# Four-layer graph network: the histogram steps of layer 0 placed inside its scatter loop

**Profiler page.** The page is one execution under the profiler, slowest core; times in us unless marked ns, Lnnn a source line. Parts: engine busy times, 40 slices in busy tenths (PEclk is TensorE's granted clock), DMA queues, the critical chain, the costliest instruction groups (busy, mean ns, idle before and its releaser), DMA issues. The chain is left out here.

```text
span 3227.7 us, 49191 instructions
## 1 busy us (share of the span) xinstructions
PE 2131.0 (66%) x10561; PEld 1497.1 (46%) x10561; DVE 2131.4 (66%) x8711; ACT 1683.3 (52%) x4589; POOL 1611.5 (50%) x1511
## 2 busy tenths in 40 slices
PE   3673333637785777877854887887766777773665
PEld 1232331535553665666641333443335666662554
DVE  5698323308885988888866777777736444451999
ACT  2492001217883665565645888888955444440222
POOL 3200556350006888888827555665607777774000
PEclk9896666769995777677766999999988888786999
DMA  2397323429997777878737999999966555542998
GB/s 68 106 362 310 57 38 76 122 33 287 326 327 266 243 244 235 241 245 244 241 73 218 290 286 284 291 291 287 284 166 208 184 184 184 184 151 90 311 315 283
DMA packets 494679, 696.61 MB, mean 216 GB/s; under 512 B 66363, under 2 KB 357398, under 8 KB 485932
## 3 DMA queue, kind: packets, MB, share of 16 engines
q1 hardware_dynamic: 416414, 511.30, 50.3%
q0 software_dynamic: 63360, 130.75, 15.5%
q10 hardware_dynamic: 14736, 52.96, 4.4%
HBM read 394.91 MB, written 327.18 MB: 224 GB/s over the span
## 5 line engine op out<-in xcount | busy, mean ns | idle before, releaser
L262 POOL DMA_INDIRECT xs<-x_d,table_src x400 | 384.7, 962 | 358.8 <-DVE x L1491 132.6
L262 POOL DMA_INDIRECT xs<-n_d,srcI x200 | 245.6, 1228 | 326.7 <-DVEq L1140 270.7
L262 POOL DMA_INDIRECT xd<-n_d,dstI x200 | 230.2, 1151 | 61.0 <-issue 53.3
L262 POOL DMA_INDIRECT xd<-x_d,table_dst x200 | 210.9, 1054 | 65.1 <-issue 64.8
L1705 POOL DMA_INDIRECT r_d<-rd,out_row x200 | 196.7, 983 | 62.3 <-issue 59.2
L1828 PE MATMUL bank<-xs,same 128*128 128x129 f32 x400 | 105.4, 352 | 131.2 <-DVE same L1770 66.4
L1646 PE MATMUL bank<-nmsg,same 128*128 128x128 f32 x400 | 100.0, 333 | 130.1 <-ACT sums L1578 74.1
L1646 PEld LDWEIGHTS bank<-nmsg,same 128*128 128x128 f32 x400 | 61.5, 194 | 267.0 <-ACT sums L1578 206.0
L457 POOL DMA_INDIRECT sum_d<-add,to x40 | 65.2, 1630 | 233.9 <-ACT add L654 223.4
L257 ACT ACTIVATE root<-tmp,eps 128x4 f32<-128x4 f32 (+3 forms) x253 | 76.7, 303 | 191.2 <-DVE tmp L233 190.8
L238 DVE RECIPROCAL rs<-root 128x4 f32<-128x4 f32 (+3 forms) x253 | 52.1, 206 | 185.0 <-ACT root L257 168.1
(11 more groups left out here) (383 smaller groups left out, 7273.2 us busy)
## 6 DMA issues: line engine op xcount, KB each, us to landing
n_d<-T SPq DMA_DIRECT2D x98, 528.0 KB, 3.6
nt<-n_d SPq DMA_DIRECT2D x49, 1056.0 KB, 7.1
r<-r_d SPq DMA_DIRECT2D x98, 520.0 KB, 5.4
bc<-dst_d SPq DMA_DIRECT2D x170, 256.0 KB, 4.7
r_d<-nv SPq DMA_DIRECT2D x49, 528.0 KB, 8.2
v_d<-nv SPq DMA_DIRECT2D x49, 528.0 KB, 7.9
nv<-v_d SPq DMA_DIRECT2D x49, 528.0 KB, 4.2
x_d<-x SPq DMA_DIRECT2D x100, 256.0 KB, 3.2
```

Source lines behind the costliest of these rows:

```text
L262: pool.indirect_dma_start(out=out, out_offset=None, in_=table, in_offset=bass.IndirectOffsetOnAxis(ap=index, axis=0)).then_inc(s, 16)
```

**Starting point.**

| what | value |
|---|---|
| median of three runs | 3224.34 us |
| the profiled execution, its span | 3229.51 us, 3227.7 us |
| granted TensorE clock, mean over the span | 0.826 |
| PE, DVE, ACT, POOL busy over the span | 66%, 66%, 52%, 50% |
| first convolution: first pass over edges | 45 to 153 us |
| 42 histogram steps | 153 to 262 us |
| `finalize` and start of the scatter loop | 262 to 320 us |
| scatter loop | 320 to 506 us |
| second convolution: first pass, scatter loop | 506 to 605 us, 605 to 725 us |

**Reference program.**

```python
def _hconv(x, W, b, src, dst):
    x = x @ W
    ones = jnp.ones(src.shape, x.dtype)
    deg_n = jax.ops.segment_sum(ones, src, num_segments=N_NODES)   # 50000
    deg_e = jax.ops.segment_sum(ones, dst, num_segments=N_HEDGES)  # 10000
    Dinv = jnp.where(deg_n > 0, 1.0 / deg_n, 0.0)
    Binv = jnp.where(deg_e > 0, 1.0 / deg_e, 0.0)
    he = Binv[:, None] * jax.ops.segment_sum(x[src], dst, num_segments=N_HEDGES)
    out = Dinv[:, None] * jax.ops.segment_sum(he[dst], src, num_segments=N_NODES)
    return out + b

h = jnp.maximum(_layernorm(x, axis=-1), 0.0)
x = x + _hconv(relu(_hconv(h, W1, b1, src, dst)), W2, b2, src, dst)   # layer 0
# layer 1: edge attention, layer 2: edge messages, layer 3: degree-normed convolution
```

**Change tried.** With `MORE` = 4, each of the ten iterations of the first scatter loop now holds four histogram steps: two at the head of an iteration and two further on, on VectorE and TensorE; all four at the head on ScalarE. Two steps remain behind the loop. `finalize` and the store of `meta` move behind the loop too. The zeroing DMAs go from SyncE's queue after the first pass to ScalarE's queue at the very start. GpSimd no longer gathers constants in the scatter loop; it gathers them beside the rows of the second convolution's first pass, where VectorE reads them from the landing buffer and keeps one column, `dinv`, for later.

```diff
+MORE = 4
+NTM = (NGE * (1 + MORE) + 2) * G
 # counted_to: max(NH, n * (1 + MORE) + 2), read from the new tile `counted`

 # SyncE
                         lagged(sp, n, load_bc, store_sums)
-                        if conv == 0:
-                            zero_rows = ...
-                            sp.wait_ge(zero_ready, 2)
-                            for k in range(NN // (P * 28)):
-                                sp.dma_start(sum1_d[...], zero_rows[:, 0:28 * D]).then_inc(zeroed, 16)
-                            ...
-                            sp.wait_ge(meta_ready, 1)
-                            sp.dma_start(meta_d..., meta...).then_inc(meta_out, 16)
...
                         bounded(sp, n, load_back)
+                        if conv == 0:
+                            sp.wait_ge(meta_ready, 1)
+                            sp.dma_start(meta_d..., meta...).then_inc(meta_out, 16)

 # GpSimd
                             for j in range(G):
                                 gather(pool, er[:, s, j, :], ...)
+                                if conv == 1:
+                                    gather(pool, ms[:, s, j, :], meta_d, ix[:, s, j:j + 1], ms_in[s])
+                        if conv == 1:
+                            pool.wait_ge(meta_out, 16)
                         bounded(pool, n, gathers)
                         if conv == 0:
                             pool.wait_ge(zeroed, 16 * (NN // (P * 28) + 1))
-                            pool.wait_ge(meta_out, 16)
...
-                            if conv == 0:
-                                nc.gpsimd.tensor_copy(ix[:, s, :], srcI[...]).then_inc(e["mx_ready"], 1)
-                                hold("pool", pool, e["mx_ready"], g + 1)
-                                for j in range(G):
-                                    gather(pool, ms[:, s, j, :], meta_d, ix[:, s, j:j + 1], ms_in[s])
-                                hold("pool", pool, ms_in[s], pre_count(g, s, G))
-                                nc.gpsimd.tensor_copy(ms_all[...], ms[:, s, :, :]).then_inc(ms_ready, 1)
-                                hold("pool", pool, ms_ready, g + 1)
                             pool.wait_ge(e["added"], g * (16 * G) + 16 * G)

 # TensorE
                         bounded(pe, n, sums)
-                        if conv == 0:
-                            bounded_from(pe, n, NH, histogram)
-                            ...
+                        def more_histogram(g, first):
+                            if conv == 0:
+                                for k in range(first, first + MORE // 2):
+                                    histogram(n + g * MORE + k, k % 2)
+
                         def hyperedges(g, s):
+                            more_histogram(g, 0)
...
                             last.then_inc(e["he_ps"], 1)
+                            more_histogram(g, MORE // 2)
...
                         last.then_inc(e["last_ps"], 1)
+                        if conv == 0:
+                            bounded_from(pe, n * (1 + MORE), counted_to, histogram)
...

 # ScalarE
                     act.preload_act_table(ACT.Sqrt)
+                    act.wait_ge(zero_ready, 2)
+                    for k in range(NN // (P * 28)):
+                        act.dma_start(sum1_d[...], zero_rows[:, 0:28 * D]).then_inc(zeroed, 16)
...
-                            bounded_from(act, n, NH, signs)
...
                         def rows_of_edges(g, s):
+                            if conv == 0:
+                                for k in range(MORE):
+                                    signs(n + g * MORE + k, k % 2)
...
                         lagged(act, n, rows_of_edges, additions)
+                        if conv == 0:
+                            bounded_from(act, n * (1 + MORE), counted_to, signs)
...

 # VectorE
                         def first_sums(g, s):
-                            dve.wait_ge(ms_ready, g + 1)
+                            dve.wait_ge(ms_in[s], pre_count(g, s, G))
+                            nc.vector.tensor_copy(dinv[:, bass.ds(g * G, G)], ms[:, s, :, M_DINV])
...
                         bounded(dve, n, masks)
-                            bounded_from(dve, n, NH, histogram)
...
-                            finalize()
                             dve.wait_ge(zeroed, 16 * (NN // (P * 28) + 1))
...
                         def reached(g, s):
+                            more_histogram(g, 0)
...
+                            more_histogram(g, MORE // 2)
                             dve.wait_ge(e["he_ps"], g + 3)
...
+                        if conv == 0:
+                            bounded_from(dve, n * (1 + MORE), counted_to, histogram)
+                            finalize()
```

More of the change, by code:

```diff
@@ L180, in build @@
         low_groups = sb("low_groups", [P, 1], I32)
+        counted = sb("counted", [P, 1], I32)
         high_rows = sb("high_rows", [P, G, P])
@@ L266, in groups_of_low, with groups_counted @@
             return eng.value_load(low_groups[0:1, 0:1], min_val=4, max_val=NGE)
+        def groups_counted(eng):
+            return eng.value_load(counted[0:1, 0:1], min_val=NH, max_val=NGE * (1 + MORE) + 2)
         def pre_count(g, s, dmas):
@@ L279, in build @@
             tmpI = sb("tmpI", [P, NT], I32, c)
-            split = {n: sb("sp_" + n, [P, NTP], F32, c) for n in ("hs", "ls", "hl", "hd", "ld")}
+            split = {n: sb("sp_" + n, [P, NTP if n == "hl" else NTM], F32, c) for n in ("hs", "ls", "hl", "hd", "ld")}
             cnt = sb("cnt", [P, 1], F32, c)
@@ L317, in build @@
             ms = sb("ms", [P, 2, G, 8], F32, c)
-            ms_all = sb("ms_all", [P, NT, 8], F32, c)
+            dinv = sb("dinv", [P, NT], F32, c)
             last_cols = sb("last_cols", [P, 2 * G], F32, c)
@@ L328, in build @@
             ms_in = [sem(f"ms_in{s}") for s in range(2)]
-            ms_ready = sem("ms_ready")
+            hist_ready = sem("hist_ready")
             q = [{n: sem(f"c{conv}_{n}") for n in (
-                "ix_ready", "mx_ready", "stats_link", "mixed", "rooted", "inverted", "scaled", "row_link", "h_ready", "mask_ready",
+                "ix_ready", "stats_link", "mixed", "rooted", "inverted", "scaled", "row_link", "h_ready", "mask_ready",
                 "sums_ps", "sums_in", "across_ps", "across_in", "reach_ready", "he_ps", "count_link", "binv_ready", "he_ready",
@@ L394, in stages @@
                         lagged(sp, n, load_bc, store_sums)
-                        if conv == 0:
-                            zero_rows = combine[:, :, :, :].rearrange("p s k e -> p (s k e)")
-                            sp.wait_ge(zero_ready, 2)
-                            for k in range(NN // (P * 28)):
[L399 to L402, removed]
-                            sp.wait_ge(meta_ready, 1)
-                            sp.dma_start(meta_d.rearrange("(p l) m -> p (l m)", p=NHI),
-                                         meta[:, :, :].rearrange("p l m -> p (l m)")).then_inc(meta_out, 16)
                         for s in range(2):
@@ L418, in stages @@
                         bounded(sp, n, load_back)
+                        if conv == 0:
+                            sp.wait_ge(meta_ready, 1)
+                            sp.dma_start(meta_d.rearrange("(p l) m -> p (l m)", p=NHI),
+                                         meta[:, :, :].rearrange("p l m -> p (l m)")).then_inc(meta_out, 16)
                     stages(0)
@@ L460, in scatter @@
                                                         compute_op=ALU.add).then_inc(e["added"], 16)
-                            if conv == 0:
-                                nc.gpsimd.tensor_copy(ix[:, s, :], srcI[:, bass.ds(g * G, G)]).then_inc(e["mx_ready"], 1)
-                                hold("pool", pool, e["mx_ready"], g + 1)
-                                for j in range(G):
-                                    gather(pool, ms[:, s, j, :], meta_d, ix[:, s, j:j + 1], ms_in[s])
-                                hold("pool", pool, ms_in[s], pre_count(g, s, G))
-                                nc.gpsimd.tensor_copy(ms_all[:, bass.ds(g * G, G), :], ms[:, s, :, :]).then_inc(ms_ready, 1)
-                                hold("pool", pool, ms_ready, g + 1)
                             pool.wait_ge(e["added"], g * (16 * G) + 16 * G)
@@ L501, in _ @@
                     n = groups_of_low(pe)
+                    counted_to = groups_counted(pe)
                     pe.sem_inc(hot_used, 2)
@@ L534, in stages @@
                         bounded(pe, n, sums)
-                        if conv == 0:
-                            bounded_from(pe, n, NH, histogram)
-                            pe.wait_ge(totals_ready, 1)
-                            nc.tensor.matmul(bank[5][0:NHI, 0:1], K0[0:NHI, Z_AFTER:Z_AFTER + NHI], totals[:, :], start=True,
-                                             stop=True).then_inc(offsets_ps, 1)
                         pe.wait_ge(e["sums_in"], n + 2)
@@ L577, in stages @@
```

(44 more changed lines are left out.)

**Forecast.** The prediction took the serial histogram stage and GpSimd's pace in the scatter loop as the bounds; -98 + 14 + 6 + 12 + 10 = -56 us gave 3168 us, range 3130 to 3208.

**Outcome.** Slower: a run takes 2.7% more time than it did.

The changed kernel takes 3307.45 us in the median (3303.45 to 3318.8) against 3223.92 us before: a ratio of 1.027, 95% interval 1.0251 to 1.029. It is slower by 83.5 us, and the time is 99 us above the range's upper end.

A forecast was written before the change was run, and what follows sets the result against it.

The forecast's parts named there:

- 98 us of histogram steps leave the path: Between first pass over edges and scatter loop: 40 of 42 serial steps, about 2.45 us each, removed, -98 us.
- 10 us for the zeroing at the start: At the start: zeroing now competes with the loads and first gathers for DMA, +10 us.
- 14 us for the steps in the loop: First scatter loop: four steps a group partly serialize through two buffers, 20 us a group, +14 us in all.
- 6 us for the store of constants, with the degree arithmetic as serial as before: Behind the scatter loop: degree arithmetic stays serial, but its 1.6 MB store is no longer hidden, +6 us.
- 12 us for the gathers of constants in the second pass: Second convolution's first pass: gathers of constants join 44.5 us of GpSimd work in 99 us, +12 us.
- The way to the other side: Scatter loop: clock near 0.66 or below, engines in turn, 27 us a group, about 3238 us; slower by over 1%: 0.07.

**Why the prediction was wrong.**

**The main cause.** The histogram stage that the change dissolved was not only a serial stage of arithmetic: two bulk transfers, 26 MB of zeros and a 27 MB copy of `x`, ran under it and the degree arithmetic, at 356 GB/s over 158 us. Taken out of its cover, this traffic holds up small loads that engines wait for. The first loads landed at 76.4 us instead of 22.3, and 72 us passed between the first pass and the scatter loop with DMA at full share and next to no arithmetic. With the bulk transfers left out of both kernels the changed one took 3187.39 us and the old one 3219.55, so the change would then have been 32 us faster; with them it took 3307.45 against 3223.92. The transfers cost 116 to 120 us in the changed kernel and 0.7 us in the old one. 3187.39 us lies inside the predicted range, 3130 to 3208, but by luck in part: the terms for the loop and for the second convolution's first pass were too small and others too large, as told below.

**98 us of histogram steps leave the path: this step failed.** The prediction took 40 of the 42 steps, 98 us, off the time in full. The stretch from the end of the first pass to the scatter loop was 158.0 us. With 98 us of steps gone and the 36 us of degree arithmetic moved behind the loop, the prediction implied 24 us; it measured 71.9. The step took ScalarE's 101.7 busy us of 109 as the stage's limit and passed over the DMA share of 0.99 in the same window, 153 to 262 us. In the kernel before that share cost nothing that could be measured; with the steps gone it was the limit. Without the transfers the stretch was 14.2 us.

**10 us for the zeroing at the start: wrong in size, 54.1 measured.** The zeroing began at 4.4 us, among the loads of constants, and all arithmetic waits for the last of those. Between 25 and 60 us the zeroing's queue moved 1149 packets, of 12.7 KB in the mean, and the loads' queue 1148, of 0.26 KB; SyncE issued its last load at 67.9 us instead of 17.7. With the zeroing held until the loads were in, they landed at 22.6 us, but the first pass grew by 36 us, and the kernel took 3287.93 us, 13 to 20 less. The first pass was also 7 us longer in the changed kernel, and 6 us longer when both kernels leave the transfers out. 4.6 of the 7 are set-up that the change adds: from the first arithmetic to the first group's statistics 29.2 us pass instead of 24.6, with four fills of 128x808 elements at 0.73 us each where there were fills of 128x8.

**14 us for the steps in the loop: right for the steady pace, wrong for the loop.** I estimated 20 us a group with four steps in each, and 20.2 were measured, against 18.8 before. The loop grew by 51.5 us all the same. 34 of these lie before its first scatter (50.6 us instead of 16.2 from its first tile). 13 of the 34 go back to the transfers, as without them it is 37.4 us; the rest goes with the steps, as it is 14.9 us where they have a stage of their own. The comparison with the pace before also hid what the steps cost: with neither GpSimd's gathers nor steps in it the loop runs at 12.4 us a group. With the steps in a stage of their own and the rest of the change kept, the kernel took 3243.86 us, 60 to 64 less, and still 0.7% more than the kernel before. The loop gave back 103 us for 44 us more ahead of it, so the stage had hidden the transfers, and the idle time in the loop was not room that the steps could use. Without the transfers the changed loop took 208.1 us, against 121.8 where the steps have a stage of their own: the steps added 86 us to it, of the 98 that they took alone. That VectorE, ScalarE and TensorE hand buffers on in one fixed order is the likely reason; no run changed that order.

**6 us for the store of constants, with the degree arithmetic as serial as before: too high.** The store took 7 us, from 549.0 to 556.1, where GpSimd goes on. But the stretch from the loop's end to the second convolution's first row grew by 25.4 us, not by 6 and the 36 of degree arithmetic. Before, the last scatters and the first gathers stood there alone, 35.1 us of which 22.5 are GpSimd's work; now the last scatters, up to 523 us, run beside VectorE's last two steps and degree arithmetic, from 508 to 553 us.

**12 us for the gathers of constants in the second pass: wrong in size, 39.2 measured.** Left out, they gave back 32 to 36 us (3271.78 us), and the stage took 89.0 us. The estimate set 40 gathers against a GpSimd that was busy 44.5 of 99 us and took the rest for room. But each of its gathers also brings a gap: the added ones were 40.2 us of work and 12.2 us of gaps. GpSimd now gathers without other pauses up to 666.4 us, VectorE waits 78.3 us for what it brings, and the stage's last 34 us begin only then. Its busy share, 72.3 of 131.9 us, doesn't show this.

**The sum.** The prediction had -56 us. Layer 0 came out at +89.2 us in the profiled executions: +54.1 at the start, +7.2 in the first pass, -86.1 up to the loop, +51.5 in it, +25.4 behind it, +39.2 and -2.1 in the second convolution; the medians differ by 83.5 us. So the miss of 145 us is 44 at the start, 7 in the first pass, 48 up to the loop, 38 in it and 27 in the second convolution's first pass, less 17 behind the loop and 2 at the end. The way to the other side that the prediction named, a clock near 0.66 and 27 us a group, did not happen: the clock in the loop was 0.82.

**Why small loads suffer next to a bulk copy.** With the copy cut into 2 KB pieces, same bytes and same queue, the 256 KB loads of `bcd` landed in 9.4 us instead of 45.0 with the DMA share at 1.01 in both, so full bandwidth alone doesn't hold them up. The sizes of the packets do: the copy's were 43.7 KB in the mean, those of the loads' queue 1.8 KB, and beside the zeroing the two queues moved one packet each, 1149 and 1148 in 35 us. The Trainium skill, page "DMA: Bandwidth & Descriptors", section "Queues, rings and completion order", says that each DMA engine takes turns between queues at the granularity of a packet; the trace agrees, by these counts. The kernel with the copy in pieces still took 3299.93 us, because issuing the pieces held ScalarE's queue for 76.7 us ahead of its sign rows.

**What to carry to other kernels.**

Before taking a stage apart, ask what else runs under it: a DMA share of 0.99 beside a busy engine is a second limit, and with the engine's work gone the stage shortens only down to it. Read idle time in a loop as room only after asking what pace the loop would have once its present limit is gone; here steps that pass through three engines added 86 of their 98 us, and made the loop's start longer. Read an engine's busy share over the part of a stage in which it works. And look for a place for a bulk transfer beside arithmetic that waits for no small loads: at the start, beside the first pass and ahead of the loop it cost time here, beside the histogram stage it did not.

**What the runs showed of the hardware beyond that.**

- A 256 KB load beside a 27 MB copy took 25 to 62 us in the median with the copy in 16 KB pieces and 6 to 10 us with 2 KB pieces, with the DMA share at about 1.0 in both and all transfers together at about the same rate (332 and 329 GB/s).
- Beside 14 stores of 1.8 MB on ScalarE's queue, the queue with the small loads moved one packet for each of theirs (1148 and 1149 between 25 and 60 us), whatever the sizes (0.26 and 12.7 KB in the mean), and SyncE was still issuing loads at 67.9 us instead of 17.7.
- The small pieces have their price at issue: twelve DMAs of 2 MB each kept ScalarE's queue 76.7 us instead of 7.7, and the sign rows behind them in its program waited.
- Indirect gathers issued back to back on GpSimd took 0.94 to 1.16 us each with 0.3 us between them, so 40 of them filled 52 us.
